# Gated experts in two parts: row loads four groups ahead, the shared expert between the parts, scatters in fours

### Which function is being tuned?

```python
# 32 experts, 4 of them for each token, inner width 64; the shared expert has 128
weights, indices = _gate(xf, gw, gb)
cw = jnp.zeros((T, E), xf.dtype).at[jnp.arange(T)[:, None], indices].add(weights)
def body(y, p):
    w1e, b1e, w3e, b3e, w2e, b2e, we = p
    h = jax.nn.silu(xf @ w1e + b1e) * (xf @ w3e + b3e)
    return (y + we[:, None] * (h @ w2e + b2e), None)
y, _ = jax.lax.scan(body, y0, (w1, b1, w3, b3, w2, b2, cw.T))
z = jax.nn.silu(xf @ sw1 + sb1) * (xf @ sw3 + sb3) @ sw2 + sb2
return (y + z).reshape(shape)
```

### What does the change do?

On SyncE the loads of a part run seven ahead of its stores, and the parts follow each other. On TensorE, VectorE and ScalarE the 32 groups become two loops of 16 (`blocks`), with the shared expert (`shared_all`) between them; VectorE's splitting of the bias rows and its masks now come ahead of the first loop. GpSimd, besides the wait for the third scatter back, waits before every fourth scatter until all scatters so far have landed (`BURST`). Chunk 0 is combined from round 18 on instead of 24. Buffers of the shared expert and of the routing (`sg`, `hg`, `ohg`, `cntg`, `cwT`) lie at other places, since the groups' buffers are in use at the same time.

```diff
-ROWS_AT = 24
+ROWS_AT = 18
 IN_FLIGHT = 3
+BURST = 4
...
-        cwT = SHARE[0:E0 + 1, 3072:4096].rearrange("p (a n) -> p a n", a=2)
+        cwT = SHARE[0:E0 + 1, 0:1024].rearrange("p (a n) -> p a n", a=2)
...
-        sg = SLOT[2][:, 2048:2560]
+        sg = U[:, 1948:2460]
...
-        hg = SLOT[2][:, 2560:3584].rearrange("p (a n) -> p a n", a=2)
+        hg = U[:, 924:1948].rearrange("p (a n) -> p a n", a=2)
...
-                for c in range(BATCH):
-                    shared_up(c)
-                    if c:
-                        shared_down(c - 1)
-                shared_down(BATCH - 1)
+                def shared_all():
+
+                    for c in range(BATCH):
+                        shared_up(c)
+                        if c:
+                            shared_down(c - 1)
+                    shared_down(BATCH - 1)
+
+                def blocks(first, end):
+
+                    rows_in(first)
+                    rows_in(first + 1)
+                    for G in range(first, end + 2):
+                        if G < end:
+                            up(G)
+                        if G + 1 < end and GROUPS0[G + 1].experts is None:
+                            load_columns(G + 1)
+                        if first < G <= end and GROUPS0[G - 1].experts is None:
+                            turn(G - 1)
+                        if G + 2 < end:
+                            rows_in(G + 2)
+                        if 1 <= G <= len(EARLY_PREPS):
+                            heads_prep(EARLY_PREPS[G - 1], 5 + G % 2)
+                        if G >= first + 2:
+                            down(G - 2)
+
...
+                blocks(*PART_GROUPS[0])
+                shared_all()
+                blocks(*PART_GROUPS[1])
...
                     if n:
                         pool.wait_ge(sem(f"sent_{r}"), 16 * n)
+                    if sent[0] % BURST == 0:
+                        for i in range(IN_FLIGHT):
+                            if len(range(i, sent[0], IN_FLIGHT)):
+                                pool.wait_ge(sem(f"sent_{i}"), 16 * len(range(i, sent[0], IN_FLIGHT)))
                     sent[0] += 1
...
-                for G in range(XB_RING0):
-                    load(G)
-                for G in range(NG0):
-                    if G + XB_RING0 < NG0:
-                        load(G + XB_RING0)
+                def store(G):
+
                     for i in range(2):
                         drained(sp, ("YG", G, i))
...
+                for first, end in PART_GROUPS:
+                    for G in range(first, end + 7):
+                        if G < end:
+                            load(G)
+                        if first <= G - 7:
+                            store(G - 7)
```

More of the change, by code:

```diff
@@ L271, in build @@
         bias_r = SLOT[2][0:3 * E0, 128:256]
-        cntg = SLOT[2][:, 3840:4096].rearrange("p (e j) -> p e j", e=E0)
+        cntg = U[:, 8460:8716].rearrange("p (e j) -> p e j", e=E0)
         nblkg, baseg, deltag, static_at = [U[:, 11328 + 32 * i:11360 + 32 * i] for i in range(4)]
@@ L638, in gated_layer @@
                 pe.wait_ge(sem("bias_loaded"), 16)
-                rows_in(0)
-                rows_in(1)
-                for G in range(NG0 + 2):
-                    if G < NG0:
-                        up(G)
-                    if G + 1 < NG0 and GROUPS0[G + 1].experts is None:
-                        load_columns(G + 1)
-                    if 1 <= G <= NG0 and GROUPS0[G - 1].experts is None:
-                        turn(G - 1)
-                    if G + 2 < NG0:
-                        rows_in(G + 2)
-                    if 1 <= G <= len(EARLY_PREPS):
-                        heads_prep(EARLY_PREPS[G - 1], 5 + G % 2)
-                    if G >= 2:
-                        down(G - 2)
+                blocks(*PART_GROUPS[0])
+                shared_all()
+                blocks(*PART_GROUPS[1])
             def routing(s, l):
@@ L1515, in gate_values, with shared_all, blocks, between @@
                     mark(v.tensor_reduce(GAG[:, 4 * c:4 * c + 4, :], chosen_g, AX, ALU.add))
-                for c in range(BATCH):
-                    shared(c)
-                    if c:
-                        shared_add(c - 1)
-                shared_add(BATCH - 1)
-                for step in range(4):
-                    row_parts(step)
-                heads_masks()
-                for G in range(NG0 + 2):
-                    if 1 <= G <= NG0 and GROUPS0[G - 1].experts is None:
-                        turned(G - 1)
-                    if G < NG0:
-                        product(G)
-                    if G >= 2:
-                        result(G - 2)
+                def shared_all():
+                    for c in range(BATCH):
+                        shared(c)
+                        if c:
+                            shared_add(c - 1)
+                    shared_add(BATCH - 1)
+                def blocks(first, end):
+                    for G in range(first, end + 2):
+                        if first < G <= end and GROUPS0[G - 1].experts is None:
+                            turned(G - 1)
+                        if G < end:
+                            product(G)
+                        if G >= first + 2:
+                            result(G - 2)
+                        if G < end:
+                            between(G)
+                def between(G):
                     if 1 <= G <= len(EARLY_PREPS):
@@ L1544, in gated_layer @@
                         scale_ln(4 * (s + 1))
+                for step in range(4):
+                    row_parts(step)
+                heads_masks()
+                blocks(*PART_GROUPS[0])
+                shared_all()
+                blocks(*PART_GROUPS[1])
             def routing(s, l):
@@ L2048, in result, with blocks @@
                          ("YG", G, 0))
+                def blocks(first, end):
+                    rows_in(first)
+                    rows_in(first + 1)
+                    for G in range(first, end + 2):
+                        if G < end:
+                            silu(G)
+                        if G + 2 < end:
+                            rows_in(G + 2)
+                        if G >= first + 2:
+                            result(G - 2)
+                blocks(*PART_GROUPS[0])
                 for c in range(BATCH):
                     shared(c)
-                rows_in(0)
-                rows_in(1)
-                for G in range(NG0 + 2):
-                    if G < NG0:
-                        silu(G)
-                    if G + 2 < NG0:
-                        rows_in(G + 2)
-                    if G >= 2:
-                        result(G - 2)
+                blocks(*PART_GROUPS[1])
             def query(s, l, c):
```

2 lines of the change are left out of this document (1 added, 1 removed).

### What did one profiled run look like?

How to read it: one execution, slowest core, us unless ns; L and a number is a source line. 1 busy time by engine, 2 the same in 40 slices (tenths; PEclk the granted TensorE clock), 3 DMA queues, 4 the chain that set the end, 5 groups by cost and what they waited for, 6 DMA issues and landing times.

```text
span 1111.6 us, 15362 instructions
## 1 busy us (share of the span) xinstructions
PE 746.9 (67%) x5033; PEld 524.5 (47%) x5033; DVE 466.8 (42%) x1534; ACT 238.7 (21%) x419; POOL 332.9 (30%) x409
## 2 busy tenths in 40 slices
PE   4644158577647973786885399576899779663990
PEld 4542026355535651343444199533444437662980
DVE  6785204223412244244635622152433464765442
ACT  1211002111212210111321044211122246221330
POOL 5436770000020224434124300237211300874005
PEclk7555566677655665656967599866578999655995
DMA  9601210223232355100000122101000002201112
GB/s 361 280 17 41 87 45 10 76 57 85 65 93 81 88 183 204 34 22 20 1 20 29 52 69 66 49 23 29 10 1 1 1 1 75 79 17 41 56 32 83
DMA packets 63012, 71.86 MB, mean 65 GB/s; under 512 B 6484, under 2 KB 54868, under 8 KB 61653
## 3 DMA queue, kind: packets, MB, share of 16 engines
q1 hardware_dynamic: 55768, 56.19, 15.2%
q0 software_dynamic: 7168, 14.69, 4.4%
HBM read 41.74 MB, written 29.12 MB: 64 GB/s over the span
## 4 chain that ended last, share of the span: by engine, by line
PE 41%; DVE 20%; issue 13%; DMA 9%; POOL 7%; another core or an unknown queue 4%; ACT 2%; SPq 2%; DVEq 0%; POOLq 0%; ACTq 0%
PE banks L389 36%; DMA SLOT<-rows_in 6%; PE banks L569 2%; POOL SHARE L2406 2%; DVE stats L1090 1%; POOL rows_in L2420 1%; PE banks L396 1%; DVE mx L1631 1%; DMA SHARE<-rows_out,slotg 1%; POOL rstd L2267 1%; DVE SLOT L1473 1%; POOL XN L2274 1%; POOL SHARE L2395 1%; DVE SHARE L1496 1%
## 5 line engine op out<-in xcount | busy, mean ns | idle before, releaser
L389 PE MATMUL banks<-U 128*128 128x128 f32 (+3 forms) x816 | 142.3, 452 | 2.0 <-ACT U L2140 0.9
L2395 POOL DMA_INDIRECT SHARE<-rows_out,slotg x64 | 61.4, 960 | 245.9 <-DMA rows_out<-SHARE 143.8
L2267 POOL TENSOR_TENSOR rstd<-veps,neghalf 128x4 f32<-128x4 f32 x32 | 33.2, 1036 | 303.7 <-DVE veps L1098 303.5
L389 PE MATMUL banks<-SLOT 128*64 128x128 f32 (+2 forms) x508 | 103.6, 396 | 2.4 <-DVE SLOT L1473 1.4
L2406 POOL DMA_INDIRECT SHARE<-rows_out,slots x48 | 46.1, 960 | 167.3 <-DMA rows_out<-SHARE 153.7
L1631 DVE TENSOR_REDUCE mx<-banks 128x8 f32<-128x616 f32 x64 | 51.2, 799 | 105.7 <-PE banks L389 92.3
L389 PEld LDWEIGHTS banks<-U 128*128 128x128 f32 (+3 forms) x816 | 88.0, 200 | 15.3 <-issue 12.1
L389 PEld LDWEIGHTS banks<-SLOT 128*64 128x64 f32 (+2 forms) x508 | 76.3, 236 | 18.3 <-issue 10.2
L569 PE MATMUL banks<-ident,SLOT 128*128 128x128 f32 x126 | 31.3, 396 | 61.5 <-DMA SLOT<-rows_in 60.7
L2378 POOL DMA_INDIRECT rows_in<-SHARE,slotg x64 | 62.0, 969 | 27.1 <-issue 19.7
L389 PEld LDWEIGHTS banks<-U,SELECT 103*32 103x32 f32 (+1 forms) x832 | 48.9, 150 | 42.0 <-issue 37.9
(11 more groups left out here) (335 smaller groups left out, 1324.4 us busy)
## 6 DMA issues: line engine op xcount, KB each, us to landing
rows_out<-SHARE SPq DMA_DIRECT2D x44, 256.0 KB
rows_in<-U SPq DMA_DIRECT2D x2, 4096.0 KB, 23.4
SLOT<-rows_in SPq DMA_DIRECT2D x30, 256.0 KB
SLOT<-w SPq DMA_DIRECT2D x2, 2048.0 KB, 27.4
SLOT<-l1w SPq DMA_DIRECT2D x2, 2048.0 KB, 11.4
SLOT<-f SPq DMA_DIRECT2D x2, 2048.0 KB, 18.5
U<-rows_in SPq DMA_DIRECT2D x64, 64.0 KB
SLOT<-l3w SPq DMA_DIRECT2D x2, 2048.0 KB, 7.9
```

The lines of the kernel that those rows point to most:

```text
L389: return nc.tensor.matmul(out_, lhsT, rhs, start=start, stop=stop, **kw)
L2267: power = g.tensor_tensor(rstd[:, a, :], veps[:, a, :], neghalf[:], ALU.pow)
L2395: g.indirect_dma_start(YG[:, j % RING, :], None, ys[0:PART_BLOCK[p + 1] * P, :], bass.IndirectOffsetOnAxis(ap=row, axis=0))\
```

### What were the times without the change?

| | us |
|---|---|
| median of the two runs shown | 1113.61 (1108.54 to 1118.67) |
| the profiled execution, its own time | 1113.31 |
| its span, first to last instruction | 1111.6 |
| TensorE busy | 746.9 (67%) |
| VectorE busy | 466.8 (42%) |
| GpSimd busy | 332.9 (30%) |
| ScalarE busy | 238.7 (21%) |
| gated layer, shared expert on TensorE (102.3 to 181.2) | 78.9 |
| gated layer, 32 groups on TensorE (181.2 to 404.7) | 223.5 |

### Faster or slower?

Faster: a run takes 10.5% less time than it did.

| | before | after |
|---|---|---|
| median of the runs shown, us | 1113.61 (1108.54 to 1118.67) | 996.79 (995.54 to 998.05) |
| ratio, with its 95% interval | | 0.895 (0.885 to 0.905) |
| span of the profiled execution, us | 1111.6 | 996.3 |
| TensorE busy, us | 746.9 | 690.2 |

The change took 117 us off. I had said 66, with a range that ended at 1015, so the prediction was wrong, and wrong on the good side. Some executions of a kernel are over 1.5% longer than its fastest; medians here count every execution and ratios leave those out, so a ratio need not be the quotient of two medians.

The account below looks back on a forecast made before the run. TensorE was taken to bound the groups, mostly idle waiting for row loads. The terms -60.7 - 52.0 + 40.7 + 3 - 9 + 12 = -66.0 took 1113.3 to 1047.3 us, with an 8-in-10 range of 1015 to 1092.

Parts of the forecast that it names:

- What bounds: In the 32 groups TensorE's transposes wait for row loads queued behind stores; 60.7 us, all of which can go.
- I keep 0.66: TensorE's mean clock in the groups stays at 0.66 of the upper level, leaving their work at 159.5 us.
- the rival at 1001: With load waits gone, TensorE's clock rises for good in the groups, -46 us, total 1001 us; chance 0.09.
- 114 all at the upper: The groups' 159.5 us of TensorE work would take 114 us entirely at the upper clock, -46 on the sum.
- Part 0's start: Part 0's groups go before the shared expert, first transposes at 129.4 us instead of 181.42: -52.0 us.
- the burst's wait: GpSimd's pause before each four of scatters costs 1.0 us; five waits before part 0's loads cost 5 us.
- -52.0, and then +40.7, +3 and +12: Part 0's earlier start, the shared expert now between parts, one more pipeline filling and draining, and the hold during part 0.
- The hold: Long unbroken indirect DMA runs keep back other engines' signals; during part 0, about 1.5 us per four, 12 us.
- The rival in which the hold stays: Fours change nothing and part 0 moves only after the scatter run, 50.5 us instead of 12; 1086 us, chance 0.21.
- The next layer's start: Combining chunk 0 six groups earlier removes the 2.85 us wait and half of 13 us of waiting: -9 us.
- Loads not ahead: Rival: something else SyncE waits for comes as late as the stores did, +61 us, 1108 us; chance 0.05.
- slower by the landings: Rival: landings of the fours are held or slowed, needing 13 us each to lose 66 us; above 1113, chance 0.05.

Follow-up runs that it names:

- loads_late: The changed kernel with loads four ahead of the stores instead of seven; 1091.68 us, ratio 0.983 to the kernel before.
- before_loads: The kernel before with only SyncE's order changed, loads seven ahead of the stores in one list of 32; 1011.75 us, ratio 0.914.
- before_fill: The kernel before with twelve useless transposes on TensorE ahead of each wait for rows, loads as late as before; 1086.29 us, ratio 0.976.
- lf_rows18: The kernel before with loads seven ahead, scatters in fours and chunk 0 combined from round 18, shared expert not moved; 995.85 us, ratio 0.894.
- no_fours: The changed kernel without the wait before every fourth scatter (BURST = 1000), three scatters out at a time; 1033.02 us, ratio 0.928.
- loads_and_fours: The kernel before with loads seven ahead and scatters in fours, without the move and with round 24; 993.46 us, ratio 0.884.
- lf_again: The kernel before with loads seven ahead and scatters in fours, rerun beside the changed kernel on one chip; 980.82 us, ratio 0.885.
- part0_run: The changed kernel with part 0's 32 scatters in one run and only part 1's in fours; 997.76 us, ratio 0.900.

### Why was the prediction wrong?

**What bounds: right.** The waits for rows were the largest piece and went to the last: 60.7 us, as the sum said. The round of the earlier trace rows gave the reason, load behind store, and `loads_late` brought the waits back by that alone.

**The step that failed: "I keep 0.66".** The sum took the waits away and left the clock, as if it were a property of the groups. It was 0.94 and 0.93 in the two parts, and 0.96 in `before_loads`. My choice rested on one stretch, 347 us on, with 52.5 of 57.7 us busy at 0.59. But that is a stretch in which the lower level lasted; it does not say what brings it on. `before_fill` shows that: fill the waits and the clock is 0.92. Those of the earlier trace rows were 2.5 us on average, 4.2 at most, and by `before_loads` they cost twice: 53.5 us of idle time went with them and 53.5 us of work. The rule of the Trainium skill that I set against this stretch (TensorE: Matmul & The Clock Gate, section "HAM oscillation — how this bites in real kernels": waits for DMA between short pieces of matmul work throttle the clock each time) gave the rival at 1001, and the runs agree with it, though most of the waits here are shorter than those of its example. I gave it 0.09.

The term was also too small where I did price it. "114 all at the upper" was 106.0 at 0.96 in `before_loads`, so the groups' part was up to 53 and not 46; and the bounds had left out the shared expert, whose 40.7 us became 30.3. In all the work between the first transposes and the next layer's was 138.9 us instead of 159.5 + 40.7 = 200.2, 61 us less. That is more than the whole miss of 49 (115.3 between the spans, 66.0 forecast). Against it stand the 8.9 us given back in the layers behind, whose cause stays open; the other terms all but cancel.

**Part 0's start: right, to 3 us.** 132.63 against 129.4. The term that was off is the burst's wait: the pause before a four was 2.0 to 2.2 us instead of the usual 0.3, so 1.7 to 1.9 us and not 1.0, five times.

**But whose gain it was: wrong.** The sum gave the move -52.0, and then +40.7, +3 and +12: +4 in all, with the fours costing 5. In fact the fours alone end the hold, and then the shared expert lies in time in which TensorE has no rows. The move puts it into time that TensorE has a use for. With the round that belongs to the change, the moved kernel is 27 us longer by the two medians, 24 by the ratios; how much of that is the move's own stays open (`lf_rows18`). I had read the hold and the run in fours as two edits of one step and never asked what the fours do to the kernel with the shared expert where it was. The total hid it.

**The hold: right that a pause ends it, wrong in the place.** That it holds signals was argued, not shown: in `no_fours` TensorE's matmuls too were spread, with nothing shown that they waited for. I said 12 us during part 0, by 1.5 per four. TensorE's idle time in part 0 was 8.1 us, its drain of 3 included; another 7.6 lie in part 1, where VectorE and ScalarE were held up to 5.4 us beside eight gathers in a row, which I hadn't counted; TensorE's own rows put 5.1 of these down to "issue", so that they come from that hold is not shown. VectorE's placing, which I expected to be held, took 9.5 us (101.81 to 111.30) instead of 30. The rival in which the hold stays is the run `no_fours`, about 36 us longer than the changed kernel's first median, where I had 39.

**The next layer's start: right.** -9 forecast; the wait of 2.85 us went and the way to the transposed maxima is 4.5 shorter, 7.3 in all. `lf_rows18` has the same from the round alone (277.84 to 305.70, 27.9 us, and no wait), and shows a price that I had left out: where the rows of chunk 0 come late, the earlier round brings gathers beside part 1.

**Loads not ahead, and slower by the landings:** neither happened. A landing took about 2 us and not the 13 that it would have needed.

### What carries over to other kernels?

When a change removes TensorE's waits, cost the work that follows them at the upper clock too, and test it cheaply: put useless matmuls into the waits, leave all else as it is, and read the granted clock. Price each edit of a bundle alone and on top of the others: here loads ahead (-102 us) and fours (-35) bring all of it, and the kernel with these two alone, without the move and with round 24, is 2.4% faster still by the ratios (980.8 against 1007.7 us, side by side). No version ran that can be told to be faster than it. A long run of indirect DMA on GpSimd can need pauses where other engines wait for one another; its length trades the hold against the landings, and it matters only where somebody waits.

### What did the runs show of the hardware?

The lower level can last while TensorE is never idle: 35 us at 0.5 in one execution of `loads_and_fours`, while another of the same program, on another chip (`lf_again`), had 0.95 from 200 to 264 us; and 16 us at 0.5 in the changed kernel (396 to 412). What brings the upper level back then, no run here shows. The same program came out between 977 and 1011 us, with mean clocks of 0.756 and 0.718, so two kernels a per cent apart need to be run side by side, several times.

Useless work can pay: 360 transposes, none of them needed, made the kernel before 2.4% faster (1.5 to 3.3%).

A run of indirect DMAs holds up engines that wait neither for GpSimd nor for its data. Beside the scatters the longest wait of ScalarE or VectorE was under 1 us with pauses after two, 3.8 us after four (4.3 in `lf_again`), 7.5 after eight, and 22 to 30 us in an unbroken run of all 64, but only 2.4 us beside part 0's 32 in `part0_run`. TensorE was slowed too: sixteen matmuls that otherwise took 1.2 to 2.0 us were spread over 14.7 us in `no_fours`, and ScalarE's 22 us there are in the main the wait for them. What in the chip does this, no run here shows.
